# Rotary parts made feature-major, with the two halves stacked by DMA

### What is the reference?

```python
def _apply_rope(t):
    cos, sin = (jnp.cos(ang), jnp.sin(ang))
    t1, t2 = (t[..., :R // 2], t[..., R // 2:])
    return jnp.concatenate([t1 * cos - t2 * sin, t2 * cos + t1 * sin], axis=-1)

kv_c = x @ W_kvd + b_kvd
keys_c = heads(kv_c @ W_ku + b_ku, HD)
keys_r = _apply_rope(heads(kv_c @ W_kr + b_kr, RD))
q_c = x @ W_qd + b_qd
queries_c = heads(q_c @ W_qu + b_qu, HD)
queries_r = _apply_rope(heads(q_c @ W_qr + b_qr, RD))
q = jnp.concatenate([queries_c, queries_r], axis=-1)
k = jnp.concatenate([keys_c, keys_r], axis=-1)
scores = jnp.einsum('bhqd,bhkd->bhqk', q, k) * scale
probs = jax.nn.softmax(jnp.where(causal[None, None], -1e9, scores), axis=-1)
```

### Which lines change?

The rotary products are made feature-major: the weights are the stationary operand and all 512 tokens the moving one. The host sorts the weights' columns so that one product holds the first halves (32 features) of the 4 heads of a group and another the second halves. VectorE adds the bias and multiplies by cosine or sine in one operation, GpSimd adds, ScalarE makes the high part and VectorE subtracts it for the low part. DMAs from SyncE's queue then put the two halves and the high and low parts on the partitions where the scores want them, 4 DMAs and 768 KB for each head; in SyncE's program they stand before bulk loads of weights. The row correction is a product of its own once in a batch ("shift") with one transpose. The transposes, the one-row bias products and some of the preparation's stores go away. The order of the interleaved work changes where these stood.

```diff
 # TensorE
-            def rotate(g, t, k, new=False):
-                tok = slice(t * P, (t + 1) * P)
-                ps = m_bank()
...
-                    for m in range(NM):
-                        three(ps[:, 0:QW], [qcT[:, hl, m, tok] for hl in (HI, LO)], [wr[:, hl, m, :] for hl in (HI, LO)], m == 0, False)
-                    nc.tensor.matmul(ps[:, 0:QW], selr[:, 0, :], brow[:, g * QW:(g + 1) * QW],
-                                     start=False, stop=True, skip_group_check=True).then_inc(m_full, 1)
...
-                    three(ps[:, 0:KW], [kvT[:, hl, tok] for hl in (HI, LO)],
-                          [wk[:, hl, g * KW:(g + 1) * KW] for hl in (HI, LO)], True, False)
-                    nc.tensor.matmul(ps[:, 0:KW], selr[:, 1, :], brow[:, g * KW:(g + 1) * KW],
-                                     start=False, stop=True, skip_group_check=True).then_inc(m_full, 1)
+            def spin(n, kind, half, new=False):
+                ps = m_bank()
+                cols = slice(half * HF, (half + 1) * HF)
+                if kind == QQ:
...
+                    for m in range(NM):
+                        mm = three(ps[:, :], [wr[:, hl, m, cols] for hl in (HI, LO)], [qcT[:, hl, m, :] for hl in (HI, LO)], m == 0, m == NM - 1)
+                else:
...
+                    o = n % NG * KW + half * HF
+                    mm = three(ps[:, :], [wk[:, hl, o:o + HF] for hl in (HI, LO)], [kvT[:, hl, :] for hl in (HI, LO)], True, True)
+                mm.then_inc(m_full, 1)
+            def shift():
+                ps = m_bank()
+                for m in range(NM):
+                    mm = three(ps[0:NH, :], [gsp[:, hl, m, :] for hl in (HI, LO)], [qcT[:, hl, m, :] for hl in (HI, LO)], m == 0, m == NM - 1)
-            def rope(j, k):
...
-                for t in range(NT):
-                    mm = nc.tensor.transpose(ps[:, t * P:(t + 1) * P], rq[:, k, t, j * P:(j + 1) * P], idf)
             def score(j, i, after_y=False):
                 if i == 0:
                     pe.wait_ge(m_free, pl.since(("q", j % 2)))
+                    pe.wait_ge(pack_in[j % 2], 64 * (pl.at("s") // (2 * NT) + 1))
 # SyncE
+            def pack(n):
+                k, rows = n % 2, slice(n % GH * 32, (n % GH + 1) * 32)
+                sp.wait_ge(rot_lo, 4 * (n // GH + 1))
+                if n >= 2:
+                    sp.wait_ge(s_full, NT * (n - 1))
+                for l in range(2):
+                    to = slice(64 * l, 64 * l + 64)
+                    sp.dma_start(q2[to, k, :].bitcast(F32), qr[rows, l, :, :].bitcast(F32)).then_inc(pack_in[k], 16)
+                    sp.dma_start(kk[to, k, :, :].bitcast(F32).rearrange("p l s -> p (l s)"),
+                                 kr[rows, :, :, :].bitcast(F32).rearrange("p h l s -> p h (l s)")).then_inc(pack_in[k], 16)
 # ScalarE
-            def rope(j, k):
-                hi_of(kk[:, j % 2, HI, :] if k else q2[:, j % 2, :])
+            def spun(n, kind):
+                act.wait_ge(rot_sum, told["unit", kind, n])
+                for k in range(2):
+                    if n:
+                        act.wait_ge(pack_in[k], 128 * n)
+                for half in range(2):
+                    dst = qr[:, HI, half, :] if kind == QQ else kr[:, half, HI, :]
+                    nc.scalar.activation(dst, tmp[:, kind, half, :], ACT.Copy).then_inc(rot_hi, 1)
 # VectorE
+            def spin(n, kind, half):
+                dve.wait_ge(m_full, pl.at("m", 1))
+                if half == 0 and n:
+                    dve.wait_ge(rot_lo, told["unit", kind, n - 1])
+                src, b = mb[pl.slot("m")][:, :], bspin[:, kind, 2 * (n % NG) + half:2 * (n % NG) + half + 1]
+                nc.vector.scalar_tensor_tensor(out=tmp[:, kind, half, :], in0=src, scalar=b, in1=cost, op0=ALU.add, op1=ALU.mult)
+                nc.vector.scalar_tensor_tensor(out=tmp[:, kind, 3 - half, :], in0=src, scalar=b, in1=sint, op0=ALU.add, op1=ALU.mult).then_inc(m_free, 1)
+            def spin_lo(n, kind):
+                for half in range(2):
+                    dve.wait_ge(rot_hi, told["unit", kind, n] - 1 + half)
+                    dst = [qr[:, hl, half, :] if kind == QQ else kr[:, half, hl, :] for hl in (HI, LO)]
+                    nc.vector.tensor_tensor(dst[LO], tmp[:, kind, half, :], dst[HI], ALU.subtract).then_inc(rot_lo, 1)
-                nc.vector.scalar_tensor_tensor(out=nb[:, j % 2, i:i + 1], in0=nmx[:, j % 2, i:i + 1], scalar=cb[:, i, j:j + 1],
-                                               in1=cb[:, i, j:j + 1], op0=ALU.add, op1=ALU.subtract).then_inc(s_bias, 1)
+                nc.vector.tensor_scalar(nb[:, j % 2, i:i + 1], nmx[:, j % 2, i:i + 1], cb[:, i, h:h + 1], cb[:, i, h:h + 1],
+                                        ALU.add, ALU.subtract).then_inc(s_bias, 1)
 # GpSimd
-                nc.gpsimd.tensor_tensor(o[:, :, 0, :], a, r, ALU.add)
-                nc.gpsimd.tensor_tensor(o[:, :, 1, :], a, r, ALU.add).then_inc(rotated, 1)
+            def spin_sum(n, kind):
+                pool.wait_ge(m_free, told["spin", kind, n, 1])
+                pool.wait_ge(m_free, told["spin", kind, n, 0])
+                t = tmp[:, kind, :, :]
+                nc.gpsimd.tensor_tensor(t[:, 0, :], t[:, 0, :], t[:, 2, :], ALU.subtract).then_inc(rot_sum, 1)
+                nc.gpsimd.tensor_tensor(t[:, 1, :], t[:, 1, :], t[:, 3, :], ALU.add).then_inc(rot_sum, 1)
```

The order of VectorE's program at the end of a group, where the halves of the next group's first head are made (rotate and rope are what goes):

```diff
                 score(3, 2)
-                if not last:
-                    rotate(3, 1)
+                turn(3)
                 reciprocal(3, 2)
-                turn(3)
                 score(3, 3)
                 if not last:
-                    ready(g + 1)
+                    query(h0 + 4)
+                    spin_lo(n + 1, QQ)
                 reciprocal(3, 3)
-                if not last:
-                    query(0)
-                    rope(0, 0)
-                    rope(0, 1)
```

More of the change, by code:

```diff
@@ L31 @@
 HI, LO = 0, 1
+QQ, KK = 0, 1
 class Place:
@@ L48 @@
         "kv_row": dict(m=1),
-        "rotate": dict(m=1, ab=1),
-        "group": dict(grp=1),
+        "spin": dict(m=1),
+        "shift": dict(m=1),
+        "shiftT": dict(m=1),
         "query": dict(m=1, hi=1, qm=1),
-        "rope": dict(m=1, hi=1),
         "score": dict(s=1),
@@ L230, in build @@
         wp_in = [sem(f"wp_in{i}") for i in range(2)]
+        pack_in = [sem(f"pack_in{i}") for i in range(2)]
         wps_out = [sem(f"wps_out{i}") for i in range(2)]
@@ L263, in build @@
         JOBS.append((ffn_b, P, HID, 1, None, [(ff_d[:, :, NC * FW:NF], None, HID, 1)]))
[L265 to L272, removed]
+        JOBS.append((f_row, 1, HID + FW, 1, None, [(row_d[0:2, :].unsqueeze(0), None, HID + FW, 1)]))
         NJ = len(JOBS)
@@ L543, in query, with shiftT @@
                 for m in range(NM):
-                    mm = three(ps[:, :], [wp[:, j % 2, hl, m, :] for hl in (HI, LO)], [qcT[:, hl, m, :] for hl in (HI, LO)], m == 0, m == NM - 1)
+                    mm = three(ps[0:NH, :], [gsp[:, hl, m, :] for hl in (HI, LO)], [qcT[:, hl, m, :] for hl in (HI, LO)], m == 0, m == NM - 1)
+                mm.then_inc(m_full, 1)
+                pl.done("shift")
+                pl.mark("shift", "m")
+            def shiftT():
+                pe.wait_ge(m_free, pl.since("shift"))
+                ps = m_bank()
+                for t in range(NT):
+                    mm = nc.tensor.transpose(ps[:, t * NH:(t + 1) * NH], sh[0:NH, t * P:(t + 1) * P], idf[0:NH, 0:NH])
+                mm.then_inc(m_full, 1)
+                pl.done("shiftT")
@@ L656, in _ @@
             query(1)
-            pe.wait_ge(sel_ready, 1)
-            pe.wait_ge(raw_lo, NJ)
-            pe.wait_ge(brow_in, 3 * 16)
-            for t in range(NT):
-                rotate(0, t, 0)
-                rotate(0, t, 1)
-            pl.done("group")
-            for j in range(2):
-                rope(j, 0)
-                rope(j, 1)
+            pe.wait_ge(g_lo, 1)
+            shift()
+            pe.wait_ge(raw_lo, EARLY + 1)
+            spin(0, KK, 0)
+            spin(0, KK, 1)
+            shiftT()
+            spin(0, QQ, 0)
+            spin(0, QQ, 1)
             pe.wait_ge(bias_ev, 1)
@@ L669, in _, with group @@
                 score(0, i)
-            def group(g, first, last, more):
+            def group(n, first, last, more):
+                h0 = GH * n
                 turn(0, 0)
@@ L699, in group @@
                     project(2)
-                    rope(3, 0)
-                    query(2)
-                    rope(3, 1)
+                    query(h0 + 2)
                     project(3)
-                    if not last:
-                        query(3)
-                    context(0)
+                if not last:
+                    spin(n + 1, KK, 0)
+                    spin(n + 1, KK, 1)
+                context(0)
                 turn(1, 0)
@@ L744, in group @@
                 score(3, 1)
-                if not last:
-                    rotate(g + 1, 3, 0)
```

(228 more changed lines are left out.)

639 lines of the change are left out of this document (182 added, 457 removed).

### What does the profiler show before the change?

One profiled execution on the slowest core, in us unless ns is written; L12 is line 12 of the kernel. 1 busy time (PEld: TensorE's weight loads), 2 busy tenths in 40 slices (PEclk: granted clock), 3 DMA queues, 4 the chain that ended last, 5 costly groups with the idle time before them and its releaser, 6 DMA issues.

```text
span 2345.4 us, 36186 instructions
## 1 busy us (share of the span) xinstructions
PE 2199.8 (94%) x12834; PEld 1869.2 (80%) x12834; DVE 1610.3 (69%) x5019; ACT 916.6 (39%) x2286; POOL 871.5 (37%) x1174
## 2 busy tenths in 40 slices
PE   5879999999999999999999999999999999999987
PEld 1258888788878888788888888788887888788876
DVE  4348776677776776677866777777766778667763
ACT  2225443344533444244434445334442444334441
POOL 2124333344334332443433442444424434444422
PEclk8889999999999999999999999999999999999997
DMA  8961222332232221322233222332222222332222
GB/s 325 373 207 42 77 77 104 120 115 77 78 135 97 79 82 68 122 100 77 84 122 133 77 77 95 118 104 77 77 99 105 94 90 86 143 91 85 84 65 106
DMA packets 80131, 256.23 MB, mean 109 GB/s; under 512 B 10097, under 2 KB 10257, under 8 KB 77905
## 3 DMA queue, kind: packets, MB, share of 16 engines
q1 hardware_dynamic: 76368, 242.00, 29.6%
q0 software_dynamic: 3584, 11.91, 1.4%
HBM read 222.81 MB, written 31.08 MB: 108 GB/s over the span
## 4 chain that ended last, share of the span: by engine, by line
PE 59%; DVE 23%; ACT 10%; issue 3%; DMA 3%; POOL 1%; SPq 0%; POOLq 0%; DVEq 0%
PE mb L483 12%; PE mb L485 12%; PE mb L484 11%; DVE pT L1228 4%; PE sk L483 4%; DVE sk L1211 4%; PE sk L485 4%; PE sk L484 4%; ACT pr L909 3%; PE mb L582 3%; PE mb L555 2%; DVE nb L1214 2%; DMA acc<-in_wmod 2%; PE sk L570 2%; PE sk L571 2%
## 5 line engine op out<-in xcount | busy, mean ns | idle before, releaser
L1688 POOL TENSOR_TENSOR pr<-pr,rsm 128x128 f32<-128x128 f32 (+3 forms) x512 | 369.6, 723 | 1021.5 <-DVE rsm L1222 1019.8
L909 ACT ACTIVATE pr<-sk,nb 128x128 f32<-128x128 f32 (+3 forms) x512 | 270.3, 528 | 466.2 <-DVE nb L1214 465.9
L916 ACT ACTIVATE pT<-mb 128x128 fp32r<-128x128 f32 (+3 forms) x512 | 212.6, 435 | 150.9 <-PE mb L582 141.5
L1211 DVE CUSTOM_DVE_ANT_0 sk<-sk,cst 128x128 f32<-128x128 f32 (+3 forms) x512 | 250.4, 489 | 8.4 <-PE sk L571 6.9
L1228 DVE TENSOR_TENSOR pT<-mb,pT 128x128 fp32r<-128x128 f32 (+3 forms) x512 | 237.4, 483 | 26.5 <-ACT pT L916 23.2
L1681 POOL TENSOR_TENSOR rr<-rr 128x256 f32<-128x256 f32 x256 | 191.4, 748 | 137.4 <-DVE rr L1180 134.3
L582 PE MATMUL mb<-cst,pr 128*128 128x128 f32 x1280 | 213.3, 276 | 14.3 <-DVE q L1143 9.5
L876 ACT ACTIVATE qa<-mb,qbg 128x512 fp32r<-128x512 f32 x128 | 87.7, 685 | 344.9 <-PE mb L485 189.1
L483 PE MATMUL mb<-wvo,cxT 128*128 128x512 f32 x512 | 211.6, 413 | 6.5 <-DVE acc L1242 3.2
L485 PE MATMUL mb<-wvo,cxT 128*128 128x512 f32 x512 | 202.2, 395 | 0.0
L484 PE MATMUL mb<-wvo,cxT 128*128 128x512 f32 x512 | 202.2, 395 | 0.0
(11 more groups left out here) (211 smaller groups left out, 5784.1 us busy)
## 6 DMA issues: line engine op xcount, KB each, us to landing
wvo<-wvo_d SPq DMA_DIRECT2D x33, 2048.0 KB, 7.9
wp<-wp_d SPq DMA_DIRECT2D x130, 384.0 KB, 3.2
wr<-wr_d SPq DMA_DIRECT2D x33, 780.0 KB, 4.3
xn<-in_x SPq DMA_DIRECT2D x16, 1024.0 KB, 9.2
pT<-base_d SPq DMA_DIRECT2D x8, 2048.0 KB, 7.5
rr<-in_heads_w SPq DMA_DIRECT2D x16, 576.5 KB, 8.1
cxT<-ff_d SPq DMA_DIRECT2D x8, 1056.0 KB, 10.3
wvo_d<-cxT SPq DMA_DIRECT2D x16, 512.0 KB, 8.4
```

Of the source, the lines that this page charges most:

```text
L909: nc.scalar.activation(pr[:, j % 2, o:o + w], sk[i][:, 0:w], ACT.Exp, bias=nb[:, j % 2, i:i + 1], scale=-1.0, accum_out=sm[:, j % 2, i:i + ...
L916: nc.scalar.activation(pTv[:, HI, 0:i + 1, i * P:(i + 1) * P], mb[pl.slot("m")][:, 0:w].rearrange("p (k n) -> p k n", n=P), ACT.Copy).then ...
L1211: nc.vector.tensor_tensor_reduce(ps, ps, maskt[:, S - w:S], -SCALE, 3.0e38, ALU.add, ALU.min, nmx[:, j % 2, i:i + 1]).then_inc(s_min, 1)
L1688: nc.gpsimd.tensor_tensor(pr[:, j % 2, o:o + w], pr[:, j % 2, o:o + w], rsm[:, j % 2, i:i + 1].broadcast_to([P, w]), ALU.mult).then_inc(p_ ...
```

### How long did it take before?

| what | before |
|---|---|
| median time | 2348.47 us |
| profiled execution: time, span | 2347.21 us, 2345.4 us |
| TensorE busy over the span | 2199.8 us (94%), 12,834 products and transposes |
| VectorE busy | 1610.3 us (69%) |
| ScalarE busy | 916.6 us (39%) |
| GpSimd busy | 871.5 us (37%) |
| chain that ended last | TensorE 59%, VectorE 23%, ScalarE 10%, issue 3%, DMA 3% |
| from 500 to 550 us | TensorE busy 49.11 us, VectorE 35.89 us, ScalarE 20.15 us, GpSimd 20.65 us, granted clock 1.00 |
| VectorE, rotation (L1175, L1176, L1180) | 105.7, 71.1 and 71.0 us |
| VectorE, low halves of rotary queries and keys (L1143) | 88.9 and 87.4 us |
| bytes moved by DMA | 256.23 MB, mean 109 GB/s |

### Faster or slower?

Run time went up by 1.5%.

The changed kernel takes 2384.01 us (median of 4 runs, 2379.94 to 2386.86), the kernel before 2348.51 us. The ratio is 1.0153, with a 95% interval of 1.0137 to 1.0169: it is slower, by some 36 us. The profiled execution has a span of 2385.0 us.

What follows compares the result with a forecast made beforehand. The prediction took TensorE to bound the attention stage: 2348 - 158 (TensorE's shed work) + 30 (waits for copies) - 5 (shorter preparation) is 2,215 us, range 2,150 to 2,290.

Steps and rivals of the forecast that it cites:

- TensorE sheds 150 to 170 us: On TensorE, removing transposes, short rotary products and bias products (365 us) and adding 840 products (195 us) saves about 150 to 170 us.
- Its reason for using starts: TensorE's busy time counts overlapping products at full length, so a 512-column product costs 0.23 us between starts, not the recorded 0.40.
- The other engines shed work: VectorE loses 424 us and gets some 280 us, GpSimd loses 256 pairs of adds; the shorter preparation takes 5 us off.
- The copy is late only at the first head of a group: Three heads of a group have some 15 us of slack; the first has perhaps 8 us of other TensorE work.
- I charge 1 us for each of 32 groups: TensorE's wait for the copied halves at each group's first score, about 30 us in all.
- A copy of 4 to 5 us: The 768 KB DMA copy for each head, which its first score waits for, was expected to take 4 to 5 us.
- The way in which it ends slower: Each of 128 heads waits some 1.5 us for its halves, 190 us against 158, making 2,380 us; slower had chance 0.10.
- Contention by the 96 MB more: Rival explanation, posed for the follow-up experiments: the additional DMA traffic slows everything; no chance given.

### Why was the prediction wrong?

The forecast was 2,215 us, and the kernel took 2384.01. The cause of the slower time is one wait: at the first score of 24 groups TensorE stood still for about 5 us for the copied halves of the rotary queries and keys (121.4 us in all), and behind each wait it ran for a while at a lower granted clock. With the copies left out the kernel took 2211.56 us; with all of them, but the keys' copies put ahead and the queries' low halves made one step earlier on VectorE, it took 2209.96 us. So some 174 us of the measured time are this wait and its clock, and the rest of the change is worth 139 us of gain. The forecast had seen the wait coming and gone wrong on its size: 30 us in all, and nothing for the clock.

- *TensorE sheds 150 to 170 us: the size came out, the working only in part.* The forecast takes 365 us away (1,024 transposes, 1,536 short products, 256 bias products) and adds 195 us. In the kernel with the reordered copies TensorE's busy time is 157 us below that of before (2042.6 against 2199.8). But the forecast mixed two measures. It priced products by the distance of starts, and the transposes by the 150 us of their row, which is the time in which at least one of them ran; by the distance to the next start they took about 105 us in the kernel before, which would have made the sum about 125 us. The other 30 us of lower busy time lie in products that the change did not touch, and no run parts them further. Its reason for using starts, that the busy time counts overlapping products at their full length, does not hold either: 1,024 transposes of 277 ns are 284 us, and their row has 150.3. The time fell by 139 us and not by 157, because TensorE's idle time grew from 145.6 to 165.8 us. New in it are a wait of 13.8 us for the copy ahead of the first group and 16.8 us of waits around the transpose of the row correction, which the forecast did not count; others went with the old transposes.
- *The other engines shed work: right, though VectorE less than thought.* VectorE got 313 us, not 280, because the subtraction of the low halves took 996 ns in the mean and not a little under 750. It did not bound the kernel: with the copies reordered it was busy for 68% of the span, TensorE for 92%.
- *The copy is late only at the first head of a group: right.* The forecast said that low halves made after the last score of the head before would leave little slack there, and about 8 us of other work on TensorE. At the place with the longest wait that work lasts from 488.35 to 495.97, 7.6 us. But it is 24 groups and not 32: of the first groups of the 8 batches only the very first had a long wait.
- *"I charge 1 us for each of 32 groups": this is the step that failed.* A copy of 4 to 5 us was to start soon enough after the last score to be only 1 us late against some 8 us of other work. Measured are 24 waits of about 5.1 us, and with their clock 7.3 us each (174 / 24). Three things were mis-sized. First, the low halves were not ready soon after the last score but 5.9 us after it (494.36 against 488.5, at the place with the longest wait), because VectorE's program has the content query, and its wait of 1.43 us for ScalarE, in front; putting them first, alone, brought the time to 2318.98 us in one run. Second, the 768 KB were priced as one transfer of 4 to 5 us, but they are four, of which the last was issued 2.2 us after the first and landed 4.8 us later; from the low halves to the score it took 7.1 us. So the score came 13.0 us after the last one, against 7.5 us of other work. Copying the keys, which were ready, ahead of that gave 2258.75 us alone. Third, the granted clock fell to 0.50 behind each of the 24 waits, and the same 10,860 products took 66.4 us longer than in the kernel with the copies reordered; the forecast had nothing for that.
- *The way in which it ends slower was named* (each of 128 heads waits 1.5 us, 2,380 us): that the time was met almost exactly is chance. It came from 24 long waits and a lower clock, not from 128 short waits, and a slower kernel was given a chance of 0.10.

Contention by the 96 MB more that the DMA moves was a rival. It is refuted as a main cause: the reordered kernel moves the same 352.20 MB and is as fast as the one without the copies, which moves 253.04 MB.

### What carries over to other kernels?

When a path through an engine is replaced by a DMA, price it from the operation that produces the data: what stands before that operation in its engine's program, the issue of each copy in turn, then the landing of the last one, and only then compare with the work that the waiting engine still has. Where TensorE's order is fixed, send what is ready early in a copy of its own, and make the last operand of a copy before work that is not urgent; here two such reorderings turned 1.5% slower into 5.8% faster with no work removed, though the copies then land only 0.1 to 0.4 us before they are needed. A gap on TensorE is worth more than its length when the granted clock falls behind it: here 110 us of idle time brought 66 us of slower products.

### What did the runs show of the hardware that was not expected?

The clock did not answer to every gap alike. In the kernel after, the granted clock fell to 0.50 behind all 24 gaps of about 5 us; with the low halves made earlier, behind 21 of 24 gaps of about 2.9 us; with the keys' copies put ahead, behind 7 of 24 gaps of about 1.8 us, but not behind the longest of those, of 2.39 us. So a shorter gap lowered the clock more seldom, but its length alone did not decide; what else does was not measured.

VectorE's subtraction of two operands in SBUF is slowed while GpSimd combines the rotary halves. The timeline of the kernel after, at a place where the two meet:

```profile
479.99 1.29 POOL L1602 TENSOR_TENSOR rr<-rr 128x512 f32<-128x512 f32 x1
...
480.60 2.92 DVE L1129 TENSOR_TENSOR rr<-rr 128x512 fp32r<-128x512 f32 x2
...
481.24 1.73 POOL L1603 TENSOR_TENSOR rr<-rr 128x512 f32<-128x512 f32 x1
```

Two subtractions take 2.92 us here and 1.28 us at 493.08, where GpSimd was idle. Over the whole trace, 64 of the 128 subtractions met no operation of GpSimd and took 0.68 us each; 50 met one of its two operations on the rotary halves (L1602, L1603), and 49 of these took 1.2 to 1.8 us; that is why their mean is 996 ns. GpSimd is slowed as well: L1603 took 1.73 us in the mean where it met a subtraction and 1.37 us elsewhere. Why the two engines slow each other was not tested by a run of its own.
